# Maxima rows sent half a step earlier in the attention stage of a vision tower, values and constants loaded behind them

## The chip, the cores and the metric

The kernel runs on one core of one Trainium2 chip. The metric is the device time of one execution in microseconds (us). The engines are PE (TensorE), DVE (VectorE), ACT (ScalarE), POOL (GpSimd) and SP (SyncE, which here only issues DMAs; its queue is written SPq in the profile).

## What is computed

64 images of 224x224x3 are cut into 14x14 patches, so 196 tokens each, and embedded into 256 channels. Then follow one attention layer and one mixture of experts with a shared network, each with a residual. The change lies in the attention alone:

```python
scores = (term1 + term3 + _rel_shift(term2 + term4)) / jnp.sqrt(dk)   # per image and head, 16 heads, dk = 16
attn = jax.nn.softmax(scores, axis=-1)
out = jnp.einsum('bhqk,bhkd->bqhd', attn, V).reshape(B, S, H * dv)
return out @ Wo + bo
```

The shift by one position gives each query one further key with a score of its own, which the kernel handles apart: its exponential is called en, and en times the next row's values is ev.

## The kernel before

`tower` runs `project`, `attend`, `route` and three feed-forward passes one after the other, with a barrier between them. The change is in `attend` (the profile prefixes its tiles with p_).

**Tiling.** An image has four slots of four heads each; a slot s is done in two halves c = 0, 1 of 98 queries. So an image is eight half steps, and position (i, r, c) of the 16-slot loop body is one half step; the text writes (q, c) for the half steps of an image, from (0,0) to (3,1). `where` turns a position into slot s, image k, pair of images n, slot in the image q, image in the pair g and buffer u. All five engines walk through the same positions, each with its own instruction stream, and meet at semaphores alone. So the order of the work on an engine is the order in which `position` of that engine is written.

**One half step on PE** (`position` at the end of `attend`): `stage_v` of the slot before (products of probabilities and values, L1008 and L1012), `stage_s` of the slot six ahead (raw scores for the row maxima, L961 to L970, into three banks psS), `stage_e` of this slot (scores with the maxima subtracted, L985 into psF, L995 to L998 into psE), and last one item of the table TAIL.

**Maxima.** DVE reduces each psS bank (L886, L892). After the last slot of an image, which is at (1,1) for the image after the current one, it makes the negated maxima nm and the exponent ea in a chain of five operations (L899 to L909, signal mch). PE transposes nm (item "mtr", L1032), DVE copies the result to mrow (L914, signal mrow_ok) and SP sends it with four DMAs (L723) into two rows of each of the operands L and U. `stage_e` of that image waits for them at (0,0) (semaphore m_in, ahead of L985).

**Tail of the image before.** One PSUM bank, psM, is used in turn by all items of TAIL: "ott" (transpose of the attention output, L1040), after which DVE makes den, rden and num (L922, L924, L926) and POOL makes attn = num times rden (L809); "at" (transpose of attn, L1049), which ACT copies to attnT (L847); "wo" (output projection, L1055), which DVE adds into h1 (L932). Each occurs twice, for t = 0 and t = 1, the two halves of the image's tokens.

**en and ev.** At (2,1) ACT makes en of the next image (L842) behind its two exponentials, and POOL makes ev of it (L801) behind its two maskings (L777, L781). Both overwrite the buffer that num of the image before read, so both wait until num is there for both halves: `num_ok.at(k - 1)`. In POOL's `position` the code of ev stands ahead of that of attn.

**SP.** At (0,0) of an even image it issues eight loads of the upper half of the next pair's operands (`load_stacks`, L661 and L667) and three loads of tokens (`load_tokens`, L683: the constants cnext, the values vraw, and vnext, the same one row on). At (0,1) follows the store of h1 (L707), at (2,1) the four sends of mrow (L723), at (3,0) of an even image the clearing of expert rows (L716), at (2,1) of an odd image eight loads of the lower half for the pair after (`load_stacks`). POOL turns vraw into v32 in two copies (`values`, L765).

Of the kernel before, what the change touches and what calls it, by code (L numbers as in the profile page):

```python
# [93 lines left out]
def known(x, low, high):  # L94

    return not isinstance(x, int) or low <= x < high
# [437 lines left out]
def attend(nc, d):  # L534
# [8 lines left out]
    with stage(nc) as ctx:  # L543
# [91 lines left out]
                    position(IMAGES // 4, r, c)  # L635


        TAIL = {1: ("ott", 0), 2: ("at", 0), 3: ("wo", 0), 4: ("ott", 1), 5: ("mtr", 0), 6: ("at", 1), 7: ("wo", 1)}

        with nc.Block() as block:  # L640
            @block.sync
            def _(sp):
# [69 lines left out]
                def position(i, r, c):  # L712
                    s, k, n, q, g, u = where(i, r)
                    if c == 0 and r % 8 == 3 and known(n, 0, PAIRS):

                        sp.dma_start(d["xe"][bass.ds(n * (each * 128), each * 128), :].rearrange("(p r) c -> p r c", r=each),  # L716
                                     zero[:].unsqueeze(1).broadcast_to([128, each, C])).then_inc(rinsed.sems[u], 16)
                    if c == 1 and q == 2 and known(k, -1, IMAGES - 1):
                        g1, u1 = (g + 1) % 2, (r + 4) // 8 % 2
                        sp.wait_ge(mrow_ok.sem, mrow_ok.at(k + 1))  # L720
                        for dst in (L, U):
                            for part in range(2):
                                sp.dma_start(dst[u1][STACK + part:STACK + part + 1, :, g1 * S:g1 * S + S],  # L723
                                                     mrow[g1][HEADS * part:HEADS * (part + 1), :]).then_inc(m_in.sems[g1], 16)
                    if c == 1 and q == 0 and known(k, 2, IMAGES + 1):
                        store_h1(k - 2, g)
                    if c == 0 and r % 8 == 0 and known(n, 1, PAIRS - 1):
                        sp.wait_ge(e_ok.sem, e_ok.at(s - 1))
                        load_stacks(n + 1, 1 - u, 1)
                        sp.wait_ge(ev_ok.sem, ev_ok.at(k - 1))  # L730
                        sp.sem_inc(passed["sp"], 1)
                        sp.wait_ge(v32_ok.sem, v32_ok.at(n - 1))
                        load_tokens(n + 1, 1 - u)
                    if c == 0 and r % 8 == 4 and known(n, 1, PAIRS - 1):
                        sp.wait_ge(h1_ok.sem, h1_ok.at(k - 2))
                        load_h0(n + 1, 1 - u)
                    if c == 1 and r % 8 == 6 and known(n, 0, PAIRS - 2):
                        sp.wait_ge(e_ok.sem, e_ok.at(s - 1))
                        load_stacks(n + 2, u, 0)
# [9 lines left out]
            def _(pool):  # L749
# [34 lines left out]
                def position(i, r, c):  # L784
                    s, k, n, q, g, u = where(i, r)
                    if known(s, 0, SLOTS):
                        clear_masked(s, c)
                    if c == 0 and r % 8 == 3 and known(n, 0, PAIRS - 1):
                        pool.wait_ge(pv_ok.sem, pv_ok.at(s - 4))
                        values(n + 1, 1 - u, 0)  # L790
                    if c == 0 and r % 8 == 5 and known(n, 0, PAIRS - 1):
                        values(n + 1, 1 - u, 1)
                    if c == 0 and r % 8 == 7 and known(n, 0, PAIRS - 1):
                        bias(n + 1, 1 - u, 0)
                    if c == 0 and r % 8 == 1 and known(n, 1, PAIRS):
                        bias(n, u, 1)
                    if c == 1 and q == 2 and known(k, -1, IMAGES - 1):
                        g1, u1 = (g + 1) % 2, (r + 4) // 8 % 2
                        pool.wait_ge(en_ok.sem, en_ok.at(k + 1))
                        pool.wait_ge(num_ok.sem, num_ok.at(k - 1))  # L800
                        nc.gpsimd.tensor_tensor(  # L801
                            ev[g1][:], vnext[u1][:, 2 * g1:2 * g1 + 2, :].rearrange("p t (h d) -> p t h d", d=DK),
                            en[g1][:].unsqueeze(3).broadcast_to([TILE, 2, HEADS, DK]), ALU.mult).then_inc(ev_ok.sem, 1)
                    what, t = TAIL.get(2 * q + c, (None, 0))
                    if what == "ott" and known(k, 1, IMAGES + 1):
                        pool.wait_ge(num_ok.sem, num_ok.at(k - 1, t + 1))

                        (pool.wait_ge(at_ok.sem, at_ok.at(k - 1, 1)) if t else pool.wait_ge(at_ok.sem, at_ok.at(k - 2)))
                        nc.gpsimd.tensor_tensor(attn[:], num[:], rden[:].unsqueeze(2).broadcast_to([TILE, HEADS, DK]),  # L809
                                                           ALU.mult).then_inc(attn_ok.sem, 1)  # L810
# [126 lines left out]
            def _(pe):  # L937
# [78 lines left out]
                def position(i, r, c):  # L1016
# [9 lines left out]
                    what, t = TAIL.get(2 * q + c, (None, 0))  # L1026
                    g0 = (g + 1) % 2
                    if what == "mtr" and known(k, -1, IMAGES - 1):
                        pe.wait_ge(num_ok.sem, num_ok.at(k - 1))
                        pe.wait_ge(mch.sem, mch.at(k + 1))  # L1030
                        for h in range(2):
                            last = nc.tensor.transpose(psM16[0:2 * HEADS, h * TILE:(h + 1) * TILE],  # L1032
                                                       nm[:, h].rearrange("p l h -> p (l h)"), ident16[:])
                        last.then_inc(mtr.sem, 1)
                    if known(k, 1, IMAGES + 1):
                        if what == "ott":
                            (pe.wait_ge(h1_ok.sem, h1_ok.at(k - 1, 1)) if t else pe.wait_ge(h1_ok.sem, h1_ok.at(k - 2)))
                            pe.wait_ge(ot_ok.sem, ot_ok.at(s - 3 if t else s - 1))
                            for j in range(QUADS):
                                last = nc.tensor.transpose(psM[0:TILE, 128 * j:128 * j + 128],  # L1040
                                                           ot[g0][:, j, t * TILE:(t + 1) * TILE], ident[:])
                            last.then_inc(ott_ok.sem, 1)
                        if what == "at":
                            pe.wait_ge(attn_ok.sem, attn_ok.at(k - 1, t + 1))
                            if t and known(k, -1, IMAGES - 1):
                                pe.wait_ge(mrow_ok.sem, mrow_ok.at(k + 1))
                            a = attn[:].rearrange("p h d -> p (h d)")
                            for j in range(2):
                                last = nc.tensor.transpose(psM[:, j * TILE:(j + 1) * TILE], a[:, 128 * j:128 * j + 128],  # L1049
                                                           ident[0:TILE, 0:TILE])  # L1050
                            last.then_inc(at_ok.sem, 1)
# [1234 lines left out]
```

## Time and profile before

| | |
|---|---|
| median of 3 runs | 3269.28 us (3265.33 to 3270.79) |
| profiled execution | 3275.91 us, span of the core 3274.2 us |
| PE, PEld busy | 2944.4 us (90%), 2213.8 us (68%) |
| DVE, ACT, POOL busy | 2240.8 us (68%), 1647.5 us (50%), 1875.7 us (57%) |
| mean granted TensorE clock | 0.952 of full speed |
| bytes moved | 466.07 MB, mean 142 GB/s |

The profile's page adds up an execution of four stages with different limits. Attention runs from about 600 to 1900 us of the span. The page's waits and groups say who waited for whom; for a change in the order of work the timeline of a single image says more.

### The profile page before, as it was taken

The page shows a single profiled execution, that of the slowest core. Times are in us where ns is not written, and L with a number is a line of the kernel's source. Part 1 is how long each engine was busy: PE and PEld are TensorE (multiplying, and loading weights), DVE is VectorE, ACT ScalarE, POOL GpSimd, SP SyncE. Part 2 cuts the span into 40 slices and gives each one's busy share as a digit, 9 for nine tenths or more (in the row PEclk, how much of TensorE's full clock was granted, in tenths as well). Part 3 has the DMA queues.
Part 4 walks back from the last instruction along what each step waited for, and adds up shares of the span by engine and source line. Part 5 has one row for each costly group of instructions (what it writes and reads, how often), then busy time and mean ns, then how long its engine had stood idle before and what let it go on. Part 6 is the DMA issues. An engine that isn't in the chain of part 4 may idle for free. (4 is left out here: it accounts for less than half of the span.)

```text
span 3274.2 us, 106570 instructions
## 1 busy us (share of the span) xinstructions
PE 2944.4 (90%) x43750; PEld 2213.8 (68%) x43835; DVE 2240.8 (68%) x5627; ACT 1647.5 (50%) x3331; POOL 1875.7 (57%) x2093
## 2 busy tenths in 40 slices
PE   7999998399999999999999947799999899999998
PEld 6887777277777777777777712466666666666665
DVE  5888787567777777777777647776333377777775
ACT  5677776156656655656666634444444322222221
POOL 2545455256666666666666634546677156666666
PEclk9999999589999999999999969899999999999999
DMA  5776766636666555556665346333675443778432
GB/s 163 225 217 207 218 206 186 167 109 164 156 160 157 152 147 147 148 156 166 166 165 156 95 138 201 98 78 82 166 176 170 98 82 71 110 112 112 74 57 37
DMA packets 594705, 466.07 MB, mean 142 GB/s; under 512 B 289385, under 2 KB 571549, under 8 KB 593780
## 3 DMA queue, kind: packets, MB, share of 16 engines
q1 hardware_dynamic: 549528, 430.82, 50.2%
q0 software_dynamic: 44736, 29.00, 5.3%
q8 instruction: 321, 5.26, 0.7%
q14 instruction: 120, 0.98, 0.1%
HBM read 230.00 MB, written 212.77 MB: 135 GB/s over the span
## 5 line engine op out<-in xcount | busy, mean ns | idle before, releaser
L2035 POOL DMA_INDIRECT out<-ex_y,ex_rows x248 | 413.2, 1666 | 298.6 <-DVE ex_y L2138 242.2
L892 DVE TENSOR_REDUCE p_mx<-p_psS 98x2 f32<-98x390 f32 (+1 forms) x1024 | 527.6, 557 | 0.0
L833 ACT ACTIVATE p_after<-p_psF 98x392 f32<-98x392 f32 x512 | 254.8, 498 | 475.6 <-PE p_psF L985 465.0
L836 ACT ACTIVATE p_probs<-p_psE 98x392 f32<-98x392 f32 x1024 | 450.1, 496 | 0.8 <-PE p_psE L995 0.8
L777 POOL TENSOR_SCALAR_AFFINE_SELECT p_after<-p_after 98x392 f32<-98x392 f32 x512 | 275.0, 537 | 288.6 <-ACT p_after L833 288.0
L886 DVE COPY_PREDICATED p_psS<-p_later,p_psS 98x62 f32<-98x62 uint32 x1024 | 217.8, 226 | 275.0 <-PE p_psS L967 178.7
L961 PE MATMUL p_psS<-p_K,p_L 96*32 96x96 bf16 (+7 forms) x8192 | 315.8, 226 | 54.6 <-DVE p_later L873 31.6
L781 POOL TENSOR_SCALAR_AFFINE_SELECT p_probs<-p_probs 98x392 f32<-98x392 f32 x512 | 275.0, 537 | 86.7 <-ACT p_probs L836 85.5
L970 PE MATMUL p_psS<-p_K,p_U 96*32 96x194 bf16 (+6 forms) x7168 | 310.0, 219 | 8.8 <-issue 8.8
L1008 PE MATMUL p_psO<-p_probs,p_v 98*32 98x196 f32 x4096 | 292.0, 353 | 2.8 <-issue 2.5
L961 PEld LDWEIGHTS p_psS<-p_K,p_L 96*32 96x32 bf16 (+1 forms) x8192 | 245.3, 96 | 66.0 <-DVE p_later L873 31.7
L1552 ACT ACTIVATE sh_g<-sh_psG,sh_first_b 128x512 f32<-128x512 f32 (+1 forms) x200 | 135.8, 679 | 283.7 <-PE sh_psG L104 273.0
L985 PE MATMUL p_psF<-p_U,p_K 98*98 98x98 bf16 x2048 | 202.8, 223 | 48.9 <-DMA p_U<-p_mrow 47.4
L1528 POOL DMA_INDIRECT scratch_xe<-sh_xs,sh_sidx x196 | 202.8, 1035 | 74.1 <-issue 53.9
L970 PEld LDWEIGHTS p_psS<-p_K,p_U 96*32 96x32 bf16 (+1 forms) x7168 | 235.4, 98 | 12.1 <-issue 11.8
L104 PE MATMUL sh_psG<-sh_xT,sh_first_w1h 128*128 128x512 bf16 (+1 forms) x776 | 230.3, 377 | 12.6 <-DMA sh_blk<-in_blk 11.1
L104 PE MATMUL sh_psY<-sh_first_w2h,sh_gh 128*128 128x256 bf16 x784 | 214.5, 274 | 0.1
L104 PE MATMUL sh_psY<-sh_first_w2h,sh_gl 128*128 128x256 bf16 x784 | 214.4, 274 | 0.0
L104 PE MATMUL sh_psY<-sh_first_w2l,sh_gh 128*128 128x256 bf16 x784 | 214.4, 273 | 0.0
L2072 ACT ACTIVATE ex_g<-ex_psG,ex_first_b 128x512 f32<-128x512 f32 (+1 forms) x128 | 85.7, 669 | 250.0 <-PE ex_psG L104 250.0
L440 POOL TENSOR_TENSOR p_st<-p_k,p_st 128x784 bf16<-128x784 f32 x32 | 53.6, 1677 | 274.6 <-ACT p_st L327 274.6
L985 PEld LDWEIGHTS p_psF<-p_U,p_K 98*98 98x98 bf16 x2048 | 137.7, 128 | 104.4 <-DMA p_U<-p_mrow 52.3
(291 smaller groups left out, 8943.0 us busy)
## 6 DMA issues: line engine op xcount, KB each, us to landing
scratch_stack<-p_st SPq DMA_DIRECT2D x64, 784.0 KB, 6.5
p_L<-scratch_stack SPq DMA_DIRECT2D x192, 196.0 KB, 4.5
p_U<-scratch_stack SPq DMA_DIRECT2D x192, 196.0 KB, 4.4
scratch_xe<-p_zero SPq DMA_DIRECT2D x32, 1152.0 KB, 6.5
p_x<-in_x SPq DMA_DIRECT2D x16, 1344.0 KB, 11.0
p_x<-in_x SPq DMA_DIRECT2D x16, 1008.0 KB, 9.0
p_K<-scratch_stack SPq DMA_DIRECT2D x64, 196.0 KB, 4.4
p_vraw<-scratch_v SPq DMA_DIRECT2D x32, 392.0 KB
```

Of the source, the lines that this page charges most:

```text
L104: last = nc.tensor.matmul(out, a, b, start=start and k == 0, stop=stop and k == len(todo) - 1)
L777: nc.gpsimd.affine_select(after[c][:], after[c][:], pattern=[[0, 4], [-1, TILE]], compare_op=ALU.is_ge, fill=nothing, base=-2, channel_mul ...
L781: nc.gpsimd.affine_select(diagonal, diagonal, pattern=[[0, 4], [1, TILE]], compare_op=ALU.is_ge, fill=nothing, base=0, channel_multiplier= ...
L833: act.activation(after[c][:].rearrange("p h t -> p (h t)"), psF[:, 0:4 * TILE], ACT.Exp, scale=DK ** -0.5).then_inc(p_ok.sem, 1)
L836: act.activation(probs[c][:, b, :], psE[:, b, 0:PAIR], ACT.Exp, scale=DK ** -0.5).then_inc(p_ok.sem, 1)
L886: nc.vector.copy_predicated(own[:, :, OWN + 1:OWN + QUARTER], later[c][:].unsqueeze(1).broadcast_to([TILE, 2, QUARTER - 1]), own[:, :, 0:Q ...
L892: nc.vector.tensor_reduce(mx[g1][:, c, 4 * q1 + 2 * b:4 * q1 + 2 * b + 2], own, AX.X, ALU.max).then_inc(s_max.sem, 1)
L961: last = nc.tensor.matmul(bank[at:at + tall, end - count:end], low[:, cut], key[:, first:first + count], start=True, stop=True)
L970: last = nc.tensor.matmul(bank[at:at + tall, left:left + OWN - row], up[:, cut], key[:, first + row + 2:first + S], start=True, stop=True)
L985: last = nc.tensor.matmul(psF[:, j * TILE:(j + 1) * TILE], K[u][0:ROWS, h][:, mid], U[u][0:ROWS, h][:, mid], start=True, stop=True)
L1008: nc.tensor.matmul(psO[32 * j:32 * j + 32, 0:S], v32[u][:, 2 * g + c, 4 * q + j, :], probs[c][:, j // 2, (j % 2) * S:(j % 2 + 1) * S], sta ...
L2035: nc.gpsimd.indirect_dma_start(out=d["out"], out_offset=bass.IndirectOffsetOnAxis(ap=rows[w][0:height, at:at + 1], axis=0), in_=y[u][0:hei ...
```

## The change

Two halves of one rearrangement. In TAIL, "mtr" and the second "ott" change places: the maxima are transposed at (2,0) in place of (2,1), the second half's output at (2,1) in place of (2,0). The waits that guard psM and the copies follow: "mtr" waits for h1 of the first half in place of num, the second "ott" waits for the mrow copy, and the second "at" no longer does. SP sends mrow at (2,0). And SP issues the token loads at (2,1) of an even image, behind those sends, in place of (0,0) behind the operand loads; POOL's two copies of the values move from r%8 = 3 and 5 to 5 and 6.

```diff
-        TAIL = {1: ("ott", 0), 2: ("at", 0), 3: ("wo", 0), 4: ("ott", 1), 5: ("mtr", 0), 6: ("at", 1), 7: ("wo", 1)}
+        TAIL = {1: ("ott", 0), 2: ("at", 0), 3: ("wo", 0), 4: ("mtr", 0), 5: ("ott", 1), 6: ("at", 1), 7: ("wo", 1)}
...
-                    if c == 1 and q == 2 and known(k, -1, IMAGES - 1):
+                    if c == 0 and q == 2 and known(k, -1, IMAGES - 1):
                         g1, u1 = (g + 1) % 2, (r + 4) // 8 % 2
                         sp.wait_ge(mrow_ok.sem, mrow_ok.at(k + 1))
...
                         load_stacks(n + 1, 1 - u, 1)
+                    if c == 1 and r % 8 == 2 and known(n, 1, PAIRS - 1):
                         sp.wait_ge(ev_ok.sem, ev_ok.at(k - 1))
                         sp.sem_inc(passed["sp"], 1)
                         sp.wait_ge(v32_ok.sem, v32_ok.at(n - 1))
...
-                    if c == 0 and r % 8 == 3 and known(n, 0, PAIRS - 1):
-                        pool.wait_ge(pv_ok.sem, pv_ok.at(s - 4))
+                    if c == 0 and r % 8 == 5 and known(n, 0, PAIRS - 1):
+                        pool.wait_ge(pv_ok.sem, pv_ok.at(s - 6))
                         values(n + 1, 1 - u, 0)
-                    if c == 0 and r % 8 == 5 and known(n, 0, PAIRS - 1):
+                    if c == 0 and r % 8 == 6 and known(n, 0, PAIRS - 1):
                         values(n + 1, 1 - u, 1)
...
                     if what == "mtr" and known(k, -1, IMAGES - 1):
-                        pe.wait_ge(num_ok.sem, num_ok.at(k - 1))
+                        pe.wait_ge(h1_ok.sem, h1_ok.at(k - 1, 1))
                         pe.wait_ge(mch.sem, mch.at(k + 1))
...
                             (pe.wait_ge(h1_ok.sem, h1_ok.at(k - 1, 1)) if t else pe.wait_ge(h1_ok.sem, h1_ok.at(k - 2)))
+                            if t and known(k, -1, IMAGES - 1):
+                                pe.wait_ge(mrow_ok.sem, mrow_ok.at(k + 1))
                             pe.wait_ge(ot_ok.sem, ot_ok.at(s - 3 if t else s - 1))
...
                             pe.wait_ge(attn_ok.sem, attn_ok.at(k - 1, t + 1))
-                            if t and known(k, -1, IMAGES - 1):
-                                pe.wait_ge(mrow_ok.sem, mrow_ok.at(k + 1))
```

POOL's code for ev and attn is not touched; its order in `position` stays:

```python
if c == 1 and q == 2 ...:          # ev of the next image
    pool.wait_ge(en_ok.sem, en_ok.at(k + 1))
    pool.wait_ge(num_ok.sem, num_ok.at(k - 1))
    nc.gpsimd.tensor_tensor(ev[g1][:], vnext..., en[g1]..., ALU.mult)
what, t = TAIL.get(2 * q + c, (None, 0))
if what == "ott" ...:              # attn of the image before
    nc.gpsimd.tensor_tensor(attn[:], num[:], rden..., ALU.mult)
```

## Rows read from the trace of the kernel before

**Rows 1.** The page: busy time and instructions of each engine.
```profile
PE 2944.4 (90%) x43750; PEld 2213.8 (68%) x43835; DVE 2240.8 (68%) x5627; ACT 1647.5 (50%) x3331; POOL 1875.7 (57%) x2093
```
**Rows 2.** Groups, 700 to 1880 us: busy us, mean ns | idle before, releaser.
```profile
L985 PE MATMUL p_psF<-p_U,p_K 98*98 98x98 bf16 x1956 | 192.1, 222 | 39.6 <-DMA p_U<-p_mrow 38.1 <-issue 1.3
```
**Rows 3.** Timeline of DVE, copies to mrow: start us, us.
```profile
702.25 0.24 DVE L914 COPY p_mrow<-p_psM 32x196 bf16<-32x196 bf16 x1
...
1092.32 0.24 DVE L914 COPY p_mrow<-p_psM 32x196 bf16<-32x196 bf16 x1
1114.79 0.24 DVE L914 COPY p_mrow<-p_psM 32x196 bf16<-32x196 bf16 x1
...
1693.16 0.24 DVE L914 COPY p_mrow<-p_psM 32x196 bf16<-32x196 bf16 x1
1710.69 0.24 DVE L914 COPY p_mrow<-p_psM 32x196 bf16<-32x196 bf16 x1
1730.01 0.24 DVE L914 COPY p_mrow<-p_psM 32x196 bf16<-32x196 bf16 x1
...
1848.65 0.24 DVE L914 COPY p_mrow<-p_psM 32x196 bf16<-32x196 bf16 x1
```
**Rows 4.** Timeline of PE, pauses in brackets.
```profile
826.56 0.24 PE L970 MATMUL p_psS<-p_K,p_U 96*2 96x98 bf16 x1 [2.88 <-issue]
...
1060.91 0.38 PE L985 MATMUL p_psF<-p_U,p_K 98*98 98x98 bf16 x4 [1.40 <-DMA p_U<-p_mrow]
...
1100.00 0.57 PE L985 MATMUL p_psF<-p_U,p_K 98*98 98x98 bf16 x4 [2.50 <-DMA p_U<-p_mrow]
...
1717.76 0.38 PE L985 MATMUL p_psF<-p_U,p_K 98*98 98x98 bf16 x4 [1.70 <-DMA p_U<-p_mrow]
```
**Rows 5.** Windows: us, busy PE, PEld, DVE, ACT, POOL, PEclk, DMA share, GB/s.
```profile
1060.90:1067.90 7.00, 6.86 (x146) 5.47 (x150) 3.48 (x11) 3.59 (x10) 3.53 (x8) 0.76 0.61 177
1100.00:1107.00 7.00, 7.00 (x125) 5.58 (x126) 2.43 (x9) 2.88 (x7) 3.43 (x7) 0.54 0.61 178
1717.80:1724.80 7.00, 6.90 (x192) 5.71 (x193) 4.44 (x15) 5.00 (x14) 4.37 (x8) 1.00 0.49 145
```
**Rows 6.** Timeline, first "ott" at (0,1) to first "at" at (1,0).
```profile
1082.00 0.60 PE L1040 MATMUL p_psM<-p_ident,p_ot 128*98 128x128 f32 x4
...
1083.02 0.36 DVE L926 TENSOR_TENSOR p_num<-p_psM,p_ev 98x256 f32<-98x256 f32 x1
1083.73 0.62 POOL L809 TENSOR_TENSOR p_attn<-p_num,p_rden 98x256 f32<-98x256 f32 x1
...
1084.41 0.20 PEld L1049 LDWEIGHTS p_psM<-p_ident,p_attn 98*128 98x128 f32 x2 [0.30 <-POOL p_attn L809]
```
**Rows 7.** Timeline, second "ott" at (2,0) to second "at" at (3,0).
```profile
1089.51 0.60 PE L1040 MATMUL p_psM<-p_ident,p_ot 128*98 128x128 f32 x4
...
1090.70 0.36 DVE L926 TENSOR_TENSOR p_num<-p_psM,p_ev 98x256 f32<-98x256 f32 x1
...
1091.78 0.22 PE L1032 MATMUL p_psM<-p_ident,p_nm 98*32 98x98 bf16 x1
...
1092.73 0.24 ACT L842 ACTIVATE p_en<-p_ea 98x32 f32<-98x32 f32 x1
...
1093.42 1.06 POOL L801 TENSOR_TENSOR p_ev<-p_vnext,p_en 98x512 f32<-98x512 f32 x1
1093.47 0.33 PE L1049 MATMUL p_psM<-p_ident,p_attn 98*128 98x98 f32 x2
```
**Rows 8.** Timeline of SP's queue and one POOL row, 1091 to 1100 us.
```profile
1091.78 0.42 SPq L683 DMA_DIRECT2D p_cnext<-scratch_c  x1
...
1093.31 0.38 SPq L707 DMA_DIRECT2D scratch_h<-p_h  x1
1093.74 1.17 SPq L723 DMA_DIRECT2D p_L<-p_mrow  x2
...
1099.08 0.61 POOL L765 COPY p_v<-p_vraw 98x512 f32<-98x512 f32 x1 [3.62 <-issue]
```

## The prediction

> **What bounds the kernel now.** I read the page first: PE is busy for 90% of the span, no other engine for more than 68% [rows 1], so time is won or lost where PE stands still. The groups of the attention stage come next. Behind L985 stand 38.1 us of PE idle, released by the transfer of mrow [rows 2]; outside that window the same line waits 9.3 us once, at the stage's start. That is the wait which the change goes after.
>
> The timeline of one recurring instruction gives the length of an image. The copies to mrow (L914) come once per image. Of the two intervals in a pair of images the short one, in which PE does not pause, is 1710.69 - 1693.16 = 17.53 us [rows 3], and most short ones repeat it within 0.2. From the copy at 702.25 to that at 1848.65 there are 59 intervals [rows 3], 1146.4 us; at 17.54 each they would be 1034.9. The excess is 111.5 us.
>
> The timeline of PE says what it is made of. A pause adds to the image in full: the interval from 1710.69 to 1730.01 is 19.32 [rows 3], 1.78 over, and holds a pause of 1.70 [rows 4]. A longer pause costs more than itself: after 1.40 us at 1060.91 the granted clock is at 0.76 over seven microseconds, after 2.50 us at 1100.00 at 0.54, after the 1.70 us at 1717.76 at 1.00 [rows 4, 5]. These are stretches at the lower of the clock's two levels, 1.2 in place of 2.4 GHz. I counted all 26 pauses of 1.3 us and more between 700 and 1850: all 15 of 1.96 us and more were followed by such a stretch, of the 11 of 1.30 to 1.76 us three were. Its price is what an interval is over 17.54 plus its pause: 2.4 us for the long stretch at 1100.00 (1114.79 - 1092.32 - 17.54 - 2.50) [rows 3, 4], and by the same reckoning 2.4 to 2.8 for the other long ones and 1.3 for the short ones, as that at 1060.91.
>
> **What the change removes.** Seven of the 59 intervals owe their excess to pauses put down to issue, as the 2.88 us at 826.56 [rows 4]; together with an eighth, at 709.5, such pauses return about every 116 us and have nothing to do with mrow. Those seven hold 33 us and I leave them. Of the rest, 78 us, some 8 are small waits of L961 for operand loads and scatter. That leaves 70 us for the mrow wait: 38.1 us of pause, 13 clock stretches behind it at about 1.9 us (25), and the part of the waits for operand loads that an SP queue running earlier takes away (7).
>
> Does the wait really go? Now the copy to mrow is there at 1092.56 [rows 3], but SP sends it at 1093.74, behind three token loads and the store of h1 that began at 1091.78 [rows 8]; PE is released at 1100.00 [rows 4]. In the new order nm is transposed half a step sooner (the chain mch and h1 of the first half end before the old "ott", which waited for the same h1), so the copy ends near 1090.7. SP is then just past the operand loads (1091.7), and these start earlier too, since the sends of the image before stand ahead of them on the same queue. The sends go out about 1.5 to 3 us sooner, and no longer behind 0.8 MB of tokens in the DMA queues. The waits were 0.5 to 2.6 us; nearly all should go. The first, 9.3 us, is set by the bulk loads of the start: I count nothing to 2 us.
>
> **What moves with it at no cost.** The token loads are issued some 3 us later than now. POOL wants the values at r%8 = 5 in place of 3, four half steps (8.5 us) later, where it now waits up to 3.62 us for them while PE waits for mrow anyway [rows 8]. DVE needs cnext at (1,1) of the odd image, later still. If that cover were gone POOL would stall ahead of its maskings, at some 1 to 3 us a pair. SP's waits for ev and v32 ahead of the token loads are for images long done. The mrow copy on DVE (0.24 us) takes the place of den, rden and num, about 0.8 us, and they take its place.
>
> **What the change adds.** This is where I part from its purpose. Moved to (2,1), the second "ott" stands in the half step in which ACT makes en and POOL makes ev of the next image, and both wait for num of both halves. Before, num was done at 1091.06, and en and ev at 1092.73 and 1093.42 found it there [rows 7]. Now the chain is serial: ott on PE, num on DVE, en on ACT, ev on POOL, and only then attn on POOL, because ev stands ahead of it in POOL's stream; then "at" on PE at the end of (3,0). Behind "at" in PE's stream is all the work of (3,1).
>
> The nearest thing in the trace is the first half's chain, with one half step between "ott" and "at" and neither en nor ev in it [rows 6]. From ott at 1082.00 num ends at 1083.38 (1.38 us), attn runs from 1083.73 to 1084.35, PE goes on at 1084.41 and had waited 0.30 already. So the cover is 2.1 us and the bare chain just fills it. In the second half the cover is the same: E's end to E's end, 1091.78 to 1093.47, plus 0.36 because "ott" (0.60) takes longer than "mtr" (0.24 for both parts), so 2.05 us [rows 7]. The new chain: num 1.38 to 1.55 after ott (1089.51 to 1091.06 in the second half); hand-over to ACT 0.2 (num to attn took 0.22 there, 1091.06 to 1091.28); en 0.24; hand-over 0.15 (between 0.07 and 0.24 for ACT to POOL); ev 1.06; attn 0.62; hand-over 0.06. Sum 3.71 to 3.88, less 2.05: a pause of 1.7 to 1.8. Reading the first half's chain with en and ev put in, 1.6; by the image around 1073, in which num comes 1.79 us after ott, 2.05. I take 1.7, ends 1.5 and 2.05. It falls in each image that has both an image before it and one after: 62.
>
> POOL's part of this rests on its queue. In the trace no POOL instruction passes another: L801 and L809 stand in program order in every image I looked at. The Trainium skill (TensorE: Matmul & The Clock Gate, section "Architectural detail: the array is 16× 32×32, not 1× 128×128") states the same as a rule, that GpSimd works its queue strictly first in, first out. If POOL could take attn ahead of ev, en and ev would drop out and the pause would be the first half's 0.3 us, a gain of some 50 us in all; by the rule it stays at 1.7.
>
> The new pause lies between the two groups of clock observations: 3 of 11 below it, 15 of 15 above. I take half, at 1.6 us: 0.8 us per image.
>
> **The sum.** 62 x (1.7 + 0.8) = 155, less 70, is +85 us. On the profiled execution's 3275.9 that is 3361; the median of the runs shown is 6.6 lower, so 3354, and I say 3355. The mrow wait cannot offset the new pause: with PE 1.7 us later at (0,0) the transfer has more room still.
>
> **The rivals.**
> 1. The forecast, 2.6% slower: a pause of 1.7 us in 62 images, the lower clock behind half of them. Chance 0.48.
> 2. The pause without the clock. 62 x 1.7 - 70 = +35, so 3304; with 1.5 us and half of the issue pauses absorbed (-16) 3276. For it: 8 of 11 pauses of its size were harmless. The Trainium skill (TensorE: Matmul & The Clock Gate, section "Why this matters for your kernels") holds that only pauses longer than every one counted here bring the clock down; by that rule this rival is the result. The trace speaks against the rule, as 18 shorter ones did. Chance 0.22.
> 3. The pause with the clock nearly always. The two transposes on both sides of it may make it count for more, or it is 2 us. 62 x (1.9 + 1.9) - 70 = +166, so 3435. For it: 15 of 15 from 1.96 us on. Chance 0.18.
> 4. Faster: en and ev do not hold up attn, and the mrow wait goes. The mechanism is the one intended, the place L985, the price -70 us, so 3199. It decides as soon as the new pause at L1049 stays under 70/62 = 1.1 us without clock stretches. Against it: ev alone is 1.06 us, and the chain without it fills its cover. Chance 0.07.
> 5. The change does not do what it says: the DMA queues, not SP, hold mrow back, and it lands no earlier. But the new pause would then give it 1.7 us; if only 40 us of the 70 go, +85 becomes +115 and the result 3384, without the clock's part 3334. Chance 0.05.
>
> **How the numbers follow.** The range takes rivals 1, 2, 3 and 5 but for their outer ends: 3280 to 3445. Outside are rival 4, the lowest end of 2 and the highest of 3, together under 0.2. A measurement of this kernel tells 0.2%, 6.5 us, from no change. Slower by more: 0.48 + 0.18 + 0.05 and 0.18 of the 0.22 of rival 2, 0.89. Faster: 0.07. Within: the 0.04 that is left of rival 2.
>
> **What would show it.** Right: L1049 paused by L809 at every second "at", 1.5 to 2 us each, some 100 us in all; ev (L801) directly ahead of the second attn (L809) on POOL; en waiting for num; the group L985 left with a few us from mrow; clean intervals between L914 copies near 19.2; more and shorter clock stretches, now behind L1049. Wrong: L1049's pauses under 1.1 us, or L985 still waiting for mrow. The token move is wrong if L765 or L899 wait for their DMAs.

## The result, and the profile after

The changed kernel takes 3341.39 us (median of 4, 3336.2 to 3347.35) against 3270.03 for the kernel before in the same comparison: a ratio of 1.021, 95% interval 1.0178 to 1.0241. It is slower, by 71 us. The forecast was +85 and 3355 us, with a range of 3280 to 3445. Its profiled execution took 3345.1 us with a span of 3343.4.

The groups of PE in the attention stage, 700 to 1800 us, answer to [rows 2]: the wait for mrow is gone, and its place is taken by a wait at the second "at" (now L1050). Columns as there: busy us, mean ns | idle before, releaser.

```profile
L986 PE MATMUL p_psF<-p_U,p_K 98*98 98x98 bf16 x1736 | 171.8, 223 | 0.0
...
L1050 PE MATMUL p_psM<-p_ident,p_attn 98*128 98x98 f32 x216 | 41.5, 274 | 70.9 <-POOL p_attn L810 67.2
```

The timeline of one image, from the second "ott" at (2,1) to the second "at" at (3,0), answers to [rows 6, 7]:

```profile
1086.62 0.60 PE L1043 MATMUL p_psM<-p_ident,p_ot 128*98 128x128 f32 x4
...
1087.69 0.36 DVE L927 TENSOR_TENSOR p_num<-p_psM,p_ev 98x256 f32<-98x256 f32 x1
1087.85 0.54 POOL L782 TENSOR_SCALAR_AFFINE_SELECT p_probs<-p_probs 98x392 f32<-98x392 f32 x1 [0.17 <-ACT p_probs L837]
...
1088.16 0.23 ACT L843 ACTIVATE p_en<-p_ea 98x32 f32<-98x32 f32 x1 [0.38 <-DVE p_num L927]
...
1088.43 0.50 PE L996 MATMUL p_psE<-p_L,p_K 98*98 98x196 bf16 x4
...
1088.48 1.06 POOL L802 TENSOR_TENSOR p_ev<-p_vnext,p_en 98x512 f32<-98x512 f32 x1
...
1089.49 0.62 POOL L810 TENSOR_TENSOR p_attn<-p_num,p_rden 98x256 f32<-98x256 f32 x1
...
1090.16 0.39 PE L1050 MATMUL p_psM<-p_ident,p_attn 98*128 98x98 f32 x2 [1.23 <-POOL p_attn L810]
```

num is there at 1088.05, but attn starts 1.4 us later: POOL is at its masking until 1088.39 and then does ev first. PE is done with the scores of (3,0) at 1088.93 and stands still for 1.23 us. It does so in every image: between the copies to mrow at 702.53 and 1899.97, 59 images apart, there are 60 pauses of this kind with 73.2 us in all, the most of them 1.19 to 1.28 us.

The intervals between those copies, as in [rows 3], show what it costs. DVE's timeline has two of them one after the other:

```profile
1085.96 0.24 DVE L915 COPY p_mrow<-p_psM 32x196 bf16<-32x196 bf16 x1
...
1104.83 0.24 DVE L915 COPY p_mrow<-p_psM 32x196 bf16<-32x196 bf16 x1
```

An image without another pause now takes 18.87 us where it took 17.54, 1.32 to 1.33 more. The 59 intervals come to 1197.4 us against 1146.4, +51.0. The span has grown by 69.2 us: the other 18 are 8 us between the last copy counted and the last L985 (33.7 us before, 41.8 now: the drain of the last images) and 10 us in the later stages, where nothing was changed.

Windows over 700 to 1800 us, the first of before, the second of after (us, busy PE, PEld, DVE, ACT, POOL, granted clock, DMA share, GB/s):

```profile
700.00:1800.00 1100.00, 1024.00 (x27529) 819.38 (x27532) 814.54 (x2603) 668.77 (x1758) 703.60 (x1190) 0.96 0.59 156
```

```profile
700.00:1800.00 1100.00, 1009.90 (x26380) 793.59 (x26376) 776.85 (x2500) 653.09 (x1681) 672.29 (x1138) 0.94 0.55 148
```

PE has worked through 26380 matmul records in place of 27529 in the same time, at a lower mean clock. In the 59 intervals I count 42 stretches at the lower clock where there were 18, 150 us in place of 96. All 42 stand behind a pause at L1050, three of them behind pauses of only 0.97 to 1.08 us, the others behind 1.19 to 1.46.

### The profile page after: what moved, and what is told of

Its sections match the earlier page's. It is cut to its first block and busy times, and to the rows that moved or that the text cites. A ratio compares the mean times of both kernels' runs of the same rounds, so it can differ in the third digit from the quotient of the medians.

```text
span 3343.4 us, 106508 instructions
## 1 busy us (share of the span) xinstructions
PE 2983.7 (89%) x43750; PEld 2223.2 (66%) x43835; DVE 2237.9 (67%) x5627; ACT 1662.2 (50%) x3331; POOL 1872.7 (56%) x2093
## 5 line engine op out<-in xcount | busy, mean ns | idle before, releaser
L962 PE MATMUL p_psS<-p_K,p_L 96*32 96x64 bf16 (+7 forms) x8192 | 314.5, 225 | 47.7 <-DVE p_later L874 31.1
L782 POOL TENSOR_SCALAR_AFFINE_SELECT p_probs<-p_probs 98x392 f32<-98x392 f32 x512 | 273.8, 535 | 101.9 <-ACT p_probs L837 101.4
L2073 ACT ACTIVATE ex_g<-ex_psG,ex_b 128x512 f32<-128x512 f32 (+1 forms) x128 | 85.7, 669 | 229.9 <-PE ex_psG L104 229.9
```

Of the source, the lines that this page charges most:

```text
L782: nc.gpsimd.affine_select(diagonal, diagonal, pattern=[[0, 4], [1, TILE]], compare_op=ALU.is_ge, fill=nothing, base=0, channel_multiplier= ...
L962: last = nc.tensor.matmul(bank[at:at + tall, end - count:end], low[:, cut], key[:, first:first + count], start=True, stop=True)
```

## The experiments

All ratios are to the kernel before on the same chip.

**1. attn ahead of ev.** The prediction's central claim is that POOL's order makes the pause.

```diff
+                    what, t = TAIL.get(2 * q + c, (None, 0))
+                    if what == "ott" and known(k, 1, IMAGES + 1):
...
+                        nc.gpsimd.tensor_tensor(attn[:], num[:], ..., ALU.mult).then_inc(attn_ok.sem, 1)
                     if c == 1 and q == 2 and known(k, -1, IMAGES - 1):
...
                         nc.gpsimd.tensor_tensor(ev[g1][:], ..., ALU.mult).then_inc(ev_ok.sem, 1)
-                    what, t = TAIL.get(2 * q + c, (None, 0))
-                    if what == "ott" and known(k, 1, IMAGES + 1):
...
-                        nc.gpsimd.tensor_tensor(attn[:], num[:], ..., ALU.mult).then_inc(attn_ok.sem, 1)
```

> The changed kernel, with POOL's two operations at (2,1) exchanged: attn of the image before stands ahead of ev of the next image. Nothing else moves; en and ev still wait for num of both halves. Theory A (POOL's order makes the pause): in the trace of after POOL is done with its masking L782 at 1088.39 and num at 1088.05, so attn can run from 1088.4 to 1089.0, and PE, which now goes on at 1090.16 after 1.23 us, should pause 0 to 0.3 us at the second 'at'. The clock stretches behind it go too. Interval between mrow copies near 17.6, time 3341 - 62 x 1.1 - 40 x 1.5 = about 3213, below before. Theory B (the half step is too short for ott, num, attn whatever their order): pause 1 us or more, time above 3320. Theory C (half step is long enough but ev, now later, holds up someone else): pause gone at L1050, a new one on DVE's num or on POOL's maskings, time 3240 to 3300.

Measured: 3247.81 us, ratio 0.9907 (0.9875 to 0.9939). The same kernel on another chip gave 0.9886 (below). The pauses of over 1 us at L1050 are gone (9.2 us are left in small waits), and PE's groups in the window of 700 to 1800 us show where the rest of the gain stayed:

```profile
L962 PE MATMUL p_psS<-p_K,p_L 96*32 96x64 bf16 (+7 forms) x7504 | 277.1, 219 | 24.5 <-issue 24.3
L971 PE MATMUL p_psS<-p_K,p_U 96*32 96x130 bf16 (+6 forms) x6568 | 271.3, 213 | 13.0 <-issue 12.7
...
L1050 PE MATMUL p_psM<-p_ident,p_attn 98*128 98x98 f32 x236 | 45.2, 274 | 9.2 <-POOL p_attn L803 0.9
```

Theory A stands: two operations exchanged on POOL turn a kernel 2.1% slower into one 0.9% faster, 3.0% apart, some 99 us. Against the changed kernel that is 60 pauses worth 1.2 us each and 36 clock stretches. But the time expected, 3213, was missed by 35 us. Pauses put down to issue, for which the profile names no releaser, grew: in the window of 700 to 1800 us they sum to 27.6 us in before, 14.8 in after and 46.7 here. A clean image takes 17.67 to 17.73 us, 0.13 to 0.19 more than in before, as two waits of some 0.09 us at L1050 stay in most images. The time lies in the range of theory C, but the pause that it needs is not there: DVE does not wait at num, and of PE's waits in the window only 1.2 us are put down to POOL's masking (L782). So theory C falls.

**2. The token loads alone**, from the kernel before.

```diff
                         load_stacks(n + 1, 1 - u, 1)
+                    if c == 1 and r % 8 == 2 and known(n, 1, PAIRS - 1):
                         sp.wait_ge(ev_ok.sem, ev_ok.at(k - 1))
...
-                    if c == 0 and r % 8 == 3 and known(n, 0, PAIRS - 1):
-                        pool.wait_ge(pv_ok.sem, pv_ok.at(s - 4))
+                    if c == 0 and r % 8 == 5 and known(n, 0, PAIRS - 1):
+                        pool.wait_ge(pv_ok.sem, pv_ok.at(s - 6))
                         values(n + 1, 1 - u, 0)
-                    if c == 0 and r % 8 == 5 and known(n, 0, PAIRS - 1):
+                    if c == 0 and r % 8 == 6 and known(n, 0, PAIRS - 1):
                         values(n + 1, 1 - u, 1)
```

> The kernel before with one part of the change alone: token loads at (2,1) behind the sends of mrow, POOL's copies of the values at r%8 = 5 and 6. TAIL and the sends stay where they were. If SP's order and the tokens ahead in the DMA queues make the mrow wait: sends go out 1.2 us sooner and have 0.8 MB less ahead of them; pauses at L985 fall from 38 us to 10 or less, the clock stretches behind them go, time about 3270 - 28 - 20 = 3222. If the operand loads ahead of both hold mrow back: waits stay, time 3265 to 3275. If the later tokens are too late for POOL or DVE: pauses at the values' copy (L765) or L899, time above 3275.

Measured: 3266.96 us, ratio 0.9944 (0.9913 to 0.9975). PE's groups, 700 to 1800 us:

```profile
L971 PE MATMUL p_psS<-p_K,p_U 96*32 96x162 bf16 (+6 forms) x6504 | 274.5, 214 | 13.2 <-issue 12.9
L986 PE MATMUL p_psF<-p_U,p_K 98*98 98x98 bf16 x1860 | 180.5, 220 | 6.3 <-issue 3.7 <-DMA p_U<-p_mrow 2.6
```

The mrow wait falls from 36.0 us (in this window; 38.1 up to 1880 us) to 2.6 without moving mtr at all: what held the transfer back was the three token loads in front of it. Again most of the gain does not arrive, and issue pauses are at 48.0 us.

**3. The half step alone**, from the kernel with attn first: the token loads go back to (0,0), the values to 3 and 5.

```diff
                         load_stacks(n + 1, 1 - u, 1)
-                    if c == 1 and r % 8 == 2 and known(n, 1, PAIRS - 1):
                         sp.wait_ge(ev_ok.sem, ev_ok.at(k - 1))
```

> The other part of the change alone, cleared of its pause: mtr at (2,0), second ott at (2,1), sends at (2,0), POOL's attn ahead of ev as in the kernel with attn first; the token loads stay at (0,0) and the copies of the values at 3 and 5. If the half step alone is enough for mrow: time as with both parts, about 3213, pauses from mrow under 10 us. If the tokens ahead in the queues are the main hold-up: sends still start near 1093.3 of an image as before or 1 us earlier, pauses from mrow 15 to 30 us, time 3235 to 3260.

Measured: 3261.54 us, ratio 0.9954 (0.9924 to 0.9983), with 53.5 us of issue pauses, the most of all.

```profile
L985 PE MATMUL p_psF<-p_U,p_K 98*98 98x98 bf16 x1832 | 178.3, 220 | 2.6 <-issue 2.4
```

The waits for mrow are gone here as well. So either part removes the same 38 us of pause; the second has little left to remove. The time lies 1.5 us above the range of the tokens theory, and its pauses of 15 to 30 us did not come. Whether both parts together (0.9907) beat the better part alone (0.9944 and 0.9954) is not settled, as the intervals overlap.

**4. A third buffer for en and ev**, in the changed kernel; on ACT the wait of en changes in the same way.

```diff
-        en = [sb(f"en{g}", [TILE, 2, HEADS]) for g in range(2)]
-        ev = [sb(f"ev{g}", [TILE, 2, HEADS, DK]) for g in range(2)]
+        en = [sb(f"en{g}", [TILE, 2, HEADS]) for g in range(3)]
+        ev = [sb(f"ev{g}", [TILE, 2, HEADS, DK]) for g in range(3)]
...
-                        pool.wait_ge(num_ok.sem, num_ok.at(k - 1))
+                        pool.wait_ge(num_ok.sem, num_ok.at(k - 2))
```

> The changed kernel with a third buffer each for en and ev, so that neither waits for num of the image before (they wait for num of the image before that). POOL's order stays: ev, then attn. The prediction counted en and two hand-overs (0.2 + 0.24 + 0.15 us) on the chain between num and attn. If that serial chain is what PE waits for: pause down by 0.4 to 0.6 us to 0.7, time 3341 - 62 x 0.5 = 3310 or less. If it is POOL's order alone, with ev held up by the masking L782 ahead of it (ended 1088.39, ev began 1088.48) and not by en: pause 1.1 to 1.25 us, time 3333 to 3343.

Measured: 3310.14 us, ratio 1.0102 (1.0045 to 1.016). The time is the one that the chain theory named, the pause nearly the one of the other. POOL's and PE's rows in an image:

```profile
1104.41 0.24 ACT L843 ACTIVATE p_en<-p_ea 98x32 f32<-98x32 f32 x1
1104.60 0.54 POOL L782 TENSOR_SCALAR_AFFINE_SELECT p_probs<-p_probs 98x392 f32<-98x392 f32 x1 [0.24 <-ACT p_probs L837]
1105.11 1.06 POOL L802 TENSOR_TENSOR p_ev<-p_vnext,p_en 98x512 f32<-98x512 f32 x1
1106.12 0.62 POOL L810 TENSOR_TENSOR p_attn<-p_num,p_rden 98x256 f32<-98x256 f32 x1
...
1106.80 0.39 PE L1050 MATMUL p_psM<-p_ident,p_attn 98*128 98x98 f32 x2 [1.11 <-POOL p_attn L810]
```

en no longer waits for num, and ev follows the masking L782 at once. The pauses go from a mean of 1.22 (73.2 us in 60) to 1.08 us (63.9 in 59): the wait for num through en was worth 0.14 us, the rest is POOL's order. But the 0.14 us per image, 8 us, cannot make a gain of 31. The clock makes it: 11 stretches at the lower clock in place of 42, 65 us in place of 150, and the mean granted clock of the window is 0.97. At about half of that in time, 85 us less at the lower clock are worth 42 us. Some of it is lost again to pauses put down to issue, which come to 42.3 us here, against 14.8 in after.

None of the 58 pauses at L1050 of up to 1.11 us was followed by a stretch. Ten of the 11 stretches stand behind pauses put down to issue of 1.49 to 2.50 us, one behind a pause of 1.38 us at L1050. The seven microseconds behind the pause shown above, and those behind one of 1.23 us in after (PE goes on at 1129.22; granted clock third from the end):

```profile
1106.80:1113.80 7.00, 7.00 (x190) 5.60 (x194) 4.54 (x14) 4.22 (x12) 3.28 (x7) 1.00 0.97 282
```

```profile
1129.20:1136.20 7.00, 6.98 (x156) 5.24 (x159) 3.19 (x9) 2.86 (x8) 3.60 (x6) 0.76 0.91 232
```

Since in after three pauses of 0.97 to 1.08 us did bring a stretch, the length of the pause alone does not decide it; what else does is open. The window of the stage:

```profile
700.00:1800.00 1100.00, 990.50 (x26747) 782.17 (x26750) 794.73 (x2536) 655.64 (x1706) 680.90 (x1156) 0.97 0.55 151
```

**5. One more POOL operation between num and attn**, in the changed kernel; nobody reads the spare tile.

```diff
+                        nc.gpsimd.tensor_copy(spare[:], vnext[u1][:, 2 * g1:2 * g1 + 2, :].rearrange("p t (h d) -> p t h d", d=DK))
                         nc.gpsimd.tensor_tensor(ev[g1][:], ...)
```

> The changed kernel with one more POOL operation right ahead of ev: a copy of the same 98x512 elements of vnext into a spare tile, about 0.61 us (as L766 takes). It changes nothing that is computed. If POOL's stream between num and attn makes the pause: pause up by 0.5 to 0.6 us to 1.75 in each of 62 images, that is 62 x 0.55 = +34 us, and, since pauses of 1.23 us already bring 42 stretches at the lower clock and 1.08 us only 11, nearly every image has one: +17 x 1.5 = 25. Time 3341 + 59 = 3400 (3380 to 3425). If something else ends PE's wait (the half step, PSUM): pause and time as in after, 3335 to 3350.

Measured: 3399.68 us, ratio 1.0346 (1.0296 to 1.0395). That this is the expected 3400 is in part luck: the kernel before took 3282.59 on this chip, so by the ratios (1.0346 to 1.021) the step is 44 us and not 58, and the clock's part, 246 us at the lower clock against 150, is by half 48 us where 25 was expected. The pause is now 1.75 us (107.0 us in 61), stretches at the lower clock number 57 for 59 images, and issue pauses have all but vanished. PE's groups and the window:

```profile
L973 PE MATMUL p_psS<-p_K,p_U 96*32 96x130 bf16 (+5 forms) x5756 | 247.1, 219 | 1.0 <-issue 1.0
...
L1052 PE MATMUL p_psM<-p_ident,p_attn 98*128 98x98 f32 x204 | 40.4, 280 | 96.8 <-POOL p_attn L812 92.6 <-issue 0.5
```

```profile
700.00:1800.00 1100.00, 990.48 (x24968) 775.01 (x24966) 734.41 (x2369) 618.48 (x1594) 667.59 (x1132) 0.90 0.52 140
```

The added copy takes 0.61 us and the pause has grown by 0.53: POOL's stream between num and attn sets PE's wait, and the clock adds its part.

**6. Where the issue pauses come from.** In the kernel with attn first they sit in or right behind the stretch in which the DMA engines are full. Windows around one of them:

```profile
1052.00:1055.00 3.00, 3.00 (x92) 2.42 (x80) 2.62 (x8) 2.16 (x6) 1.17 (x3) 1.00 1.03 351
1055.00:1058.00 3.00, 0.92 (x36) 0.69 (x36) 1.01 (x5) 0.60 (x2) 1.55 (x3) 1.00 0.84 254
1058.00:1061.00 3.00, 1.25 (x21) 1.10 (x21) 0.77 (x3) 0.23 (x1) 0.00 (x0) 0.82 0.08 23
```

The profile also shows what PE waits for there. A DMA queue of kind "instruction", q8, moves 224 transfers of 16 KB in the window of 700 to 1800 us, one for every 254 of PE's matmuls and weight loads (255 in before, 253 in experiment 5), so it carries PE's instructions. This is the queue over the window (packets, MB, share of the 16 engines), and then all queues between two of its transfers, of which one starts in 1048.6 to 1048.7 and the next in 1057.1 to 1057.2:

```profile
q8 instruction: 224, 3.67, 1.5%
```

```profile
q1 hardware_dynamic: 2776, 2.40, 90.9%
q14 instruction: 1, 0.01, 0.4%
```

For 8.5 us no instructions came, where 4.7 is the median; the late transfer ended at 1058.38, and 1.37 us later, at 1059.75, PE went on:

```profile
1059.75 0.22 PE L962 MATMUL p_psS<-p_K,p_L 96*2 96x128 bf16 x1 [3.83 <-issue]
```

All pauses of this kind behave so. In the twelve traces 304 issue pauses of over 0.5 us lie between 700 and 1800 us, and each ends 1.06 to 1.69 us after a q8 transfer did; such a moment taken at random is 2.4 to 2.9 us (median) behind one. In the kernel with attn first the DMA share in the 3 us ahead of the transfer was 0.85 or more for 91% of the pauses, and for 40% of all q8 transfers. So PE has run out of instructions, and their transfer was late while the DMA engines were full.

So the largest store of the pair, the clearing of expert rows (1152 KB), was moved to (1,1) of the odd image, in the kernels of experiments 1 and 2.

```diff
-                    if c == 0 and r % 8 == 3 and known(n, 0, PAIRS):
+                    if c == 1 and r % 8 == 5 and known(n, 0, PAIRS):
                         sp.dma_start(d["xe"][...], zero[...])
```

> The kernel with attn first, and the clearing of expert rows (1152 KB per pair, L716) issued two and a half slots later, at (1,1) of the odd image in place of (3,0) of the even one. There the trace shows DMA engines nearly idle (share 0 to 0.07). With the mrow wait gone, pauses put down to issue grew from 29 us in before to 50, and they sit in or right behind the stretch in which the DMA share is 0.85 to 1.03. If PE's instructions come late because the DMA engines are full of the pair's loads and this store: issue pauses fall from 50 to 30 or less, time 3248 - 20 to 30 = about 3222. If PE runs out of instructions by its own pace, whatever the DMAs do: pauses stay near 50, time 3240 to 3255.

> The kernel with only the token loads moved (TAIL as before), and the clearing of expert rows issued late in the same way. If full DMA engines hold up PE's instructions: issue pauses fall from 48 to 30 or less, time 3267 - 25 = about 3242, and with mrow's few pauses gone near 3230; the half step that mtr was moved is then worth 10 us or less. If not: 3260 to 3270.

Measured: 3212.34 us, ratio 0.9768 (0.9727 to 0.9808), issue pauses 30.9 us, for the one; 3257.49 us, ratio 0.9922 (0.9893 to 0.9952), issue pauses 48.8 us, for the other. The first fits, the second does not, and SP's queue shows that the edit had not done what it was for. SP had nothing to wait for ahead of the new place, so the clearing went out at once behind the loads and the store of h1: 7.3 us behind the sends of mrow in the mean where it had been 4.9 in the first kernel, 6.1 where it had been 4.8 in the second, and not ten us later. In the first even these 2.4 us were worth 1.4% (0.9907 to 0.9768, on two chips). In the second kernel:

```profile
1004.58 1.54 SPq L683 DMA_DIRECT2D p_vnext<-scratch_v  x1
1006.24 0.38 SPq L687 DMA_DIRECT2D p_h<-scratch_h  x1
1006.74 0.38 SPq L707 DMA_DIRECT2D scratch_h<-p_h  x1
1007.17 0.61 SPq L716 DMA_DIRECT2D scratch_xe<-p_zero  x1
```

**7. The clearing held back.** Now with a wait, and with the kernel of experiment 1 beside it on the same chip.

```diff
                     if c == 1 and r % 8 == 5 and known(n, 0, PAIRS):
+                        sp.wait_ge(e_ok.sem, e_ok.at(s - 1))
```

> The kernel with attn first and the clearing at (1,1) of the odd image, now held back there by a wait of SP for the scores of the slot before. Without it SP had nothing to wait for between the stores and the clearing and issued it at 1008.21 right behind the store of h1, some 3.5 us later than in the kernel with attn first alone, not two slots; so the last experiment did not do what it was for. If a full set of DMA engines holds up PE's instructions: the clearing now runs while the DMA share is 0 to 0.07, the full stretch behind the loads is 3 to 4 us shorter, issue pauses fall below the 31 us of the unheld one, time 3195 to 3215. If PE's instruction supply does not depend on it: issue pauses 30 to 50, time 3212 to 3250.

> The kernel with attn first once more, beside the one with the held clearing and on the same chip, since the two were measured on different chips before (ratios 0.991 and 0.977 to the kernel before). If the difference belongs to the clearing: ratio 0.988 to 0.994 again, issue pauses near 47 us. If it belongs to chips: 0.975 to 0.985.

> The kernel with only the token loads moved (TAIL as before) and the clearing held back in the same way. Its unheld form had the clearing at once behind the tokens (1007.17) and kept its 48 us of issue pauses. If full DMA engines are the cause: issue pauses fall to 30 or less, time 3215 to 3235. If not: 3245 to 3260.

| kernel | us | ratio, 95% interval | issue pauses, 700 to 1800 us |
|---|---|---|---|
| attn first, clearing held | 3205.59 | 0.9767 (0.9733 to 0.9801) | 20.1 |
| attn first | 3245.70 | 0.9886 (0.9850 to 0.9922) | 42.3 |
| tokens only, clearing held | 3239.38 | 0.9871 (0.9836 to 0.9906) | 42.2 |

SP's queue and three windows of the best of them; the clearing starts at 1000.94, 9.6 us behind the sends of mrow at 991.31:

```profile
998.44 0.67 SPq L707 DMA_DIRECT2D scratch_h<-p_h  x1
1000.94 0.61 SPq L716 DMA_DIRECT2D scratch_xe<-p_zero  x1
```

```profile
997.00:1000.00 3.00, 3.00 (x105) 2.26 (x105) 1.91 (x6) 1.63 (x5) 1.43 (x3) 1.00 0.90 297
1000.00:1003.00 3.00, 3.00 (x90) 2.41 (x78) 2.77 (x10) 1.88 (x6) 2.12 (x5) 1.00 0.74 250
1003.00:1006.00 3.00, 2.90 (x67) 2.23 (x66) 2.08 (x7) 2.57 (x8) 2.15 (x5) 1.00 0.95 314
```

The same three windows behind the sends in the kernel with attn first, run beside it, where the clearing starts 4.9 us after them:

```profile
1015.00:1018.00 3.00, 3.00 (x86) 2.21 (x88) 2.17 (x6) 1.63 (x6) 1.32 (x3) 1.00 0.93 289
1018.00:1021.00 3.00, 2.63 (x100) 2.20 (x88) 2.10 (x8) 2.02 (x6) 1.89 (x4) 1.00 1.03 343
1021.00:1024.00 3.00, 3.00 (x86) 2.52 (x77) 2.41 (x8) 2.18 (x7) 2.21 (x4) 1.00 0.71 231
```

The wait holds the clearing for some 5 us more only, not until the quiet stretch as expected, but in this pair that is enough to part the burst in two, and the share stays below 1. It does not stay so everywhere: of the 366 windows of 3 us in the stage 33 still reach 1, against 50 in the kernel beside it. Nor was the wait needed for the time, as experiment 6 had 0.9768 without it. PE's groups and the window of the stage:

```profile
L962 PE MATMUL p_psS<-p_K,p_L 96*32 96x130 bf16 (+3 forms) x7648 | 279.1, 218 | 8.8 <-issue 8.5
L971 PE MATMUL p_psS<-p_K,p_U 96*32 96x194 bf16 (+4 forms) x6692 | 273.6, 212 | 9.9 <-issue 9.5
```

```profile
700.00:1800.00 1100.00, 1063.15 (x29393) 844.08 (x29393) 863.58 (x2768) 726.17 (x1900) 755.03 (x1285) 1.00 0.59 163
```

The difference belongs to the clearing and not to the chip: on one chip it takes 1.2% off. No issue pause is longer than 1.37 us (2.75 in the kernel beside it), one stretch at the lower clock is left in 59 images, and 29393 matmul records fit into the window that held 26380 of the changed kernel. This version beats both kernels: 2.3% under the kernel before, some 4.3% under the changed one (0.9767 to 1.021).

With the tokens alone moved, holding the clearing helps by 0.7% (0.9871 to 0.9944, on two chips, the intervals just apart), but issue pauses only fall from 48 to 42 us, above the 30 that were expected. That late instruction transfers end these pauses is shown in every trace, and that the place of the clearing changes their number is shown on one chip; why it does so little in this arrangement stays open. Full engines are not enough for a pause either: the kernel before has 65 windows of 3 us at a share of 1 or more and 27.6 us of issue pauses, the one with attn first 53 such windows and 46.7 us.

## Why the prediction was right, and where it was off

**What bounds the kernel; the length of an image.** Right. Clean images took 17.54 us before, and the pause added to each in full: 18.87 now.

**Removed: the mrow wait.** It is gone as predicted, 38.1 us of it with its clock stretches, and the first one was not shortened (11.14 in place of 9.3 us). Experiments 2 and 3 add what the prediction did not separate: SP's order and the half step each remove it alone. Not right is "That leaves 70 us". Without the new pause the change gains 30 to 37 us (0.9907 and 0.9886). The prediction left the issue pauses untouched ("I leave them"), taking them as a fixed 33 us. They change with the kernel: 27.6 us before, 14.8 with a pause of 1.23 us per image, 8.2 with one of 1.75, and 42 to 54 in the kernels without the new pause in which the clearing stays at its place. But how much PE waits elsewhere does not settle it, as they are 42.3 with a pause of 1.08 (experiment 4). They are few where PE spends much time at the lower clock (246, 150 and 96 us in experiment 5, after and before; 34 to 79 us in experiments 1 to 4); whether a slower PE lets its instructions come in time is not shown. Only with the clearing later (experiments 6 and 7) does the full amount arrive: 2.3% is 76 us.

**Moved at no cost: token loads and values.** Right. POOL's copies of the values (L766) have no wait after the start of the stage in after, where they had 72.6 us of it in 30 waits before.

**Added: the chain num, en, ev, attn.** The mechanism was right, and its price too high: 1.7 us was predicted, 1.23 was measured as a pause and 1.32 in the interval. Both ends of the subtraction were off. The chain from ott to PE took 3.54 us (1086.62 to 1090.16) and not 3.71 to 3.88: num to en took 0.11 where I had taken 0.2, en to ev 0.09 where I had 0.15, and attn began 0.05 before ev's recorded end. The cover, from ott to the end of PE's scores, was 2.31 us (to 1088.93) and not 2.05, since I had measured it to the start of "at" in before, which the trace lets overlap with the scores. The step of the prediction that counts en and its two hand-overs as a link between num and ev was wrong: ev could not have started before the masking L782 ended at 1088.39, just when en did, and taking the wait for num away was worth 0.14 us (experiment 4). ev's place ahead of attn is what counts (experiments 1 and 5). Here the rule of the Trainium skill that GpSimd's queue is strictly first in, first out (TensorE: Matmul & The Clock Gate, section "Architectural detail: the array is 16× 32×32, not 1× 128×128") and the trace agree: attn stood 1.0 us behind ev (1088.48 to 1089.49) with num ready.

**The clock.** Half of the pauses, at 1.6 us, was predicted; it was 42 stretches in 59 intervals, at about that price: an image with one takes some 20.45 us against 18.87. With 150 - 96 = 54 us more at the lower clock, at about half of that in time, the clock cost 27 us more than before; the prediction's terms (47 for 59 images, less 25) say 22. But the reason given for the half, that the pause lies between the two groups of observations, does not hold: single pauses of 1.37 and 1.49 us brought no stretch before, and a pause of 1.23 us that recurs in every image, shorter than every one of the 26 that were counted, brought one in most. By the count such a pause should have brought few. Both parts of the term were too small besides: 47 us were added where 150 us at the lower clock cost some 75, and 25 were taken off where all of before's 96 us went, some 48. That they come out alike, 22 and 27, is luck. Rival 2, and with it the rule that pauses as short as these leave the clock alone, is refuted.

**The sum.** For the 59 intervals the prediction's terms are 100 for the pause, +22 for the clock, -38 for mrow and -7 for the waits for operand loads, together +77. Measured is +51.0: pause 59 x 1.32 = 78, clock +27, mrow -38, load waits -7, and -11 for issue pauses (28.8 to 17.9 in these intervals), which the prediction left out; that makes +49. The pause was 22 us too dear and 11 us of fewer issue pauses were missing. That the total came as near as +71 to +85 owes something to the 18 us outside these images, 8 in the drain and 10 in stages that the change does not touch.

## What to carry to other kernels

Before an item is moved to another place in a hand-written order, list what else in that place waits for its result and in which order each engine's stream takes it: here one operation that was nobody's hurry stood ahead of one that PE needed, and exchanging them was worth 3.0%. Removing a wait on the engine that bounds the kernel uncovers the next one, which can be its instruction supply; look for pauses that no releaser explains, for the instruction transfers in the profile's DMA queues, and for what fills the DMA engines just before them. And an issue position on a queue that has nothing to wait for is not a time: SP issued the clearing early, right behind the loads before it, until a wait held it.

## What the runs showed of the hardware

- TensorE's clock fell behind short pauses that recur once per image: 42 stretches at the lower clock in 59 images with pauses of 1.23 us (three of them behind 0.97 to 1.08 us), 57 with pauses of 1.75 us. Yet 58 pauses of up to 1.11 us in experiment 4 brought none. Between these two kernels lie 0.14 us of pause per image and 31 us of kernel time, with one trace each; what decides between them is open.
- PE's pauses that the profile puts down to issue are waits for instruction transfers: each of 304 ends 1.06 to 1.69 us after a transfer of 16 KB on queue q8, one of which serves some 254 matmuls and weight loads. They are not a constant of the program: between 8 and 54 us in the same 1100 us of the stage, as much as 3.83 us at once, mostly right behind stretches in which the DMA engines are full.
